# Post-norm decoder layer: cross attention in rounds of two pairs of key tiles, four products at a time

## The diff under test

`LATE` is how many pieces each cycle makes, `ORDER` is the order of the pieces, `LOWS` says behind which cycle VectorE makes the low part of a chunk, `PR` is the number of probability tiles. The scores stay one pair at a time. In even cycles no products are made, in odd cycles those of up to four tiles.

```diff
-PR = 4
+PR = 6
...
-LATE = (1, 1, 2, 2, 1, 1, 2, 2, 1, 1, 2, 2)
+LATE = (2, 1) * (CYCLES // 2)
...
-LOWS = {4: 2, 5: 6}
+LOWS = {4: 1, 5: 4}
...
-TERNARY_AT = (4, 5, 5, 6, 6, 9, 9, 10)
+TERNARY_AT = (5, 5, 6, 6, 7, 9, 9, 10)
...
-        ORDER = [(n, r) for n in range(CHUNKS) for r in ((*VALUES, 0, 1) if n < 2 else (0, 1, *VALUES))]
+        ORDER = [(n, r) for n in range(3) for r in ((*VALUES, 0, 1) if n < 2 else (0, 1, *VALUES))]
+        ORDER += [(3, 0), (3, 2), (3, 1), (4, 0), (3, 3), (3, 4), (4, 1), (3, 5), (4, 2), (5, 0), (4, 3), (4, 4),
+                  (5, 1), (4, 5), *((5, r) for r in VALUES)]
...
                 scores(c)
-                if c > 0:
-                    weigh(2 * c - 2)
-                    weigh(2 * c - 1)
+                if c % 2 == 1:
+                    for t in range(max(2 * c - 4, 0), 2 * c):
+                        weigh(t)
                 pieces(*between(c))
```

## The program it belongs to

```python
# x (16, 56, 256); ctx (16, 1500, 256); 16 heads of 16
x = _layernorm(x + self_attention(x))
# cross attention, the part that the change touches
q = proj(x, Wq, bq); k = proj(ctx, Wk, bk); v = proj(ctx, Wv, bv)
scores = einsum('bhsd,bhtd->bhst', q, k) / 4          # clipped to +-50, masked
probs = softmax(scores)
delta = (einsum('bhst,bhtd->bhsd', probs, v)) @ Wo.T + bo
x = _layernorm(x + layernorm(rs * delta) * ln_gamma + ln_beta)
# feed-forward with ternary weights
x = _layernorm(x + ffn(x))
```

## Baseline

| what | value |
| --- | --- |
| time, median of 3 runs | 102.80 us (102.79 to 102.85) |
| the profiled execution's own time | 102.78 us |
| span of its slowest core | 101.0 us (all cores 99.9 to 101.0) |
| granted TensorE clock, that core | 0.992 of full |
| busy: TensorE / VectorE / ScalarE | 91.8 / 62.8 / 56.9 us |
| the 12 cycles, first scores to last product | 36.25 us to about 81.6 us |
| L986, sum of magnitudes on VectorE | 0.68 us for one, 1.27 us for two in a row |
| L979, low part of a chunk on VectorE | 1.19 us |
| clip of the second pair ends | about 43.6 us |
| last products start after an idle time of | 0.26 us, ended by the copy of a value piece |

### One profiled run, no edit

One profiled execution on the slowest core, in us unless ns is written; L12 is line 12 of the kernel. 1 busy time (PEld: TensorE's weight loads), 2 busy tenths in 40 slices (PEclk: granted clock), 3 DMA queues, 4 the chain that ended last, 5 costly groups with the idle time before them and its releaser, 6 DMA issues.

```text
span 101.0 us, 3683 instructions; the slowest of 8 cores (99.9 to 101.0 us)
## 1 busy us (share of the span) xinstructions
PE 91.8 (91%) x1615; PEld 70.7 (70%) x1615; DVE 62.8 (62%) x153; ACT 56.9 (56%) x99; POOL 19.5 (19%) x25
## 2 busy tenths in 40 slices
PE   5999999999999997999999999999699899987900
PEld 2253668899887985889997799988499774435800
DVE  5106384982452605478748899988787555877661
ACT  4000293888467969866966886886666920017300
POOL 7982049340028300000000000000000000260020
PEclk9999999999999999999999999999999999999996
DMA  3979999999970000000000000000000000000001
GB/s 80 289 192 292 298 324 315 340 289 335 248 245 16 0 0 0 6 10 0 6 0 6 0 6 6 0 6 0 6 6 0 0 6 0 0 0 6 0 0 45
DMA packets 2879, 8.54 MB, mean 85 GB/s; under 512 B 447, under 2 KB 1071, under 8 KB 2608
## 3 DMA queue, kind: packets, MB, share of 16 engines
q1 hardware_dynamic: 2792, 8.25, 27.1%
q10 hardware_dynamic: 72, 0.06, 0.2%
HBM read 8.20 MB, written 0.11 MB: 82 GB/s over the span
## 4 chain that ended last, share of the span: by engine, by line
PE 74%; issue 10%; ACT 6%; POOL 4%; DVE 3%; POOLq 1%; DVEq 0%; ACTq 0%
PE SC L617 13%; PE SC L653 13%; PE SC L622 12%; PE A L676 10%; PE A L700 4%; PE A L622 4%; ACT P L849 3%; PE A L617 3%; PE SC L463 3%; POOL small L968 2%; PE SC L459 2%; PE A L521 1%; POOL wv_lo L933 1%; PE A L694 1%; PE A L688 1%
## 5 line engine op out<-in xcount | busy, mean ns | idle before, releaser
L849 ACT ACTIVATE P<-SC,mbias,mscale 125x896 f32<-125x896 f32 (+1 forms) x25 | 25.3, 1066 | 8.2 <-PE SC L653 8.2
L1155 DVE TENSOR_SCALAR P<-P 125x896 f32<-125x896 f32 (+1 forms) x25 | 15.1, 608 | 11.9 <-ACT P L849 11.8
L653 PE MATMUL SC<-qbd,kst 32*125 32x112 f32 x384 | 13.7, 279 | 1.5 <-ACT kst L811 0.8
L653 PEld LDWEIGHTS SC<-qbd,kst 32*125 32x125 f32 x384 | 11.6, 183 | 4.5 <-ACT P L849 1.9
L968 POOL TENSOR_TENSOR small<-small,neg_half 128x1 f32<-128x1 f32 x4 | 2.2, 554 | 60.2 <-DVE small L1219 52.5
L676 PE MATMUL A<-P,v 125*32 125x56 f32 x768 | 12.2, 214 | 0.3 <-ACT v L814 0.3
L676 PEld LDWEIGHTS A<-P,v 125*32 125x32 f32 x768 | 10.4, 110 | 1.6 <-issue 0.4
L811 ACT ACTIVATE kst<-SC,consts_sb 128x500 f32<-128x500 f32 x10 | 6.7, 678 | 2.9 <-PE SC L617 2.9
L814 ACT COPY v<-SC 125x256 f32<-125x256 f32 x18 | 6.4, 371 | 3.1 <-PE SC L622 2.8
L622 PE MATMUL SC<-wv_hi,chi 128*125 128x256 f32 x36 | 7.5, 300 | 0.0
L979 DVE TENSOR_TENSOR clo<-craw,chi 128x1000 fp32r<-128x1000 f32 x5 | 6.0, 1193 | 2.4 <-ACT chi L825 2.4
(11 more groups left out here) (198 smaller groups left out, 151.1 us busy)
## 6 DMA issues: line engine op xcount, KB each, us to landing
craw<-in_ctx_in SPq DMA_DIRECT2D x5, 500.0 KB, 9.9
up_raw<-in_w_up SPq DMA_DIRECT2D x1, 1024.0 KB, 13.1
down_raw<-in_w_down SPq DMA_DIRECT2D x1, 1024.0 KB, 14.1
rl<-in_rows_late SPq DMA_DIRECT2D x1, 640.0 KB, 9.7
first_sb<-in_first SPq DMA_DIRECT2D x1, 512.0 KB, 3.9
wo<-in_w_o SPq DMA_DIRECT2D x2, 256.0 KB, 10.0
half<-in_values SPq DMA_DIRECT2D x1, 506.0 KB, 7.7
wk_raw<-in_w_k SPq DMA_DIRECT2D x1, 256.0 KB, 8.7
```

The costliest lines, as they stand in the source:

```text
L653: mm = te.matmul(S[rg][0:CT, n:n + PAIR], kst[b][rows_g, r, CT * (i + h):CT * (i + h) + CT], qbd[rows_g, b, r, :, :], start=h == r == 0, s ...
L849: se.activation(o[:, g, :], S4[0:CT, g, n:n + HQ], ACT.Exp, bias=mbias[:, t:t + 1], scale=mscale[:, t:t + 1]).then_inc(p2_exp, 1)
L1155: ve.tensor_scalar(part, part, EXP_MAX, EXP_MIN, ALU.min, ALU.max).then_inc(p2_clip, 1)
```

## A guess before measuring

TensorE was taken to bound the cycles; minus 0.7, 0.8, 0.25 and 0.25, plus 0.6 and 0.5 to 0.7 (partly hidden) gave about minus 0.9 us: 101.9 us, 101.2 to 102.8 in 8 of 10 cases.

## Measured

The kernel now needs 2.4% more time.

The changed kernel takes 105.23 us (median of 4 runs, 104.74 to 105.88), the kernel before beside it 102.82 us (102.79 to 102.95): a ratio of 1.0236, 95% interval 1.0177 to 1.0294. Run again later, beside seven more runs of the kernel before, it was 105.34 against 103.17 us, ratio 1.0208 (1.0167 to 1.0249). The forecast was 101.9 us. These four runs lie 1.1 us apart and the four of the kernel before 0.16; but 19 later runs of the kernel before lie 1.2 us apart, so that the change widens the scatter is not shown.

The account below looks back on a forecast made before the run.

Parts of the forecast that it names:

- TensorE bounds the cycles, and its work there is only moved: In the cycles: scores of a pair 1.07 us, products of two tiles 0.92, two value pieces 1.61, one key piece 1.57.
- The waits of 0.72 and 0.77 us go: Cycle 0's added value piece fills 0.72 for first exponentials; last keys made by cycle 8 for cycle 10 remove 0.77.
- The low part of chunk 4 comes late, a wait of 0.5 to 0.7 us in cycle 2: Behind the second pair and two sums, it is ready near 46.0, needed near 45.3: about 0.7 us, summed as 0.5 to 0.7.
- About 0.6 us of waiting for exponentials in cycle 10: Cycle 10's two value pieces, 1.61 us, do not cover exponentials ending about 2.25 us after their scores.
- The prediction's way to a slower kernel: More even cycles end at the exponentials, 2.37 against 2.25 us: some 0.3 us in each of five, 103.2; slower 0.11.
- The end gains 0.25 us from one value piece fewer: At the end only one value piece, not two, waits behind the last exponentials, worth about 0.25 us.
- Six fewer entries into products save 0.1 to 0.5 us: Six entries into products are saved, each under 0.1 us: 0.1 to 0.5 us, counted as minus 0.25 in the sum.

## Looking back

### Why the prediction was wrong

**The main cause.** The change puts the products of four tiles one behind the other: 128 weight loads and 128 matmuls in about 1.8 us. TensorE's instructions come in blocks of 16 KB, 256 instructions, and on the slowest core of the profiled run the block that ends in the run of cycle 5 was used up 0.84 us before the next could be used, the one in cycle 11 0.98 us before. With a value piece put between the halves of each such run, and all else as it was, the kernel took 103.32 us (ratio to the kernel before 1.0038) in place of 105.3 us (1.0208 and 1.0236): breaking up the runs is worth about 1.9 us of a loss of 2.2 to 2.4. With 72 instructions more ahead of the cycles and the cycles themselves unchanged, both stalls left their cycles and one of 0.61 to 1.08 us came up in cycle 7, where counting in steps of 256 instructions had put it. In the traces of all the kernels with such runs, the distance from one stall of this kind to any other, counted in TensorE's instructions from the start of its program, is a multiple of 256, within one or two instructions. On the eight cores of the changed kernel the cycles take 47.2 to 47.7 us, of which 1.8 to 2.4 are such stalls; the remainder, 45.3 to 45.5 us, is what they took before (45.4). What the change gained elsewhere went into its new waits and the restarts behind the stalls.

Point by point:

- *TensorE bounds the cycles, and its work there is only moved.* Right: 92.3 us busy against 91.8. The step that failed is the one after it, the sum: it priced a run of four tiles at twice 0.92 us and took it for granted that TensorE is handed its instructions as fast as it can run them. In the kernel before nothing showed the limit, since 128 product instructions always had slow pieces and scores on both sides: in its cycles 256 instructions took 3.8 us or more, and there was no stall. In the changed kernel the blocks that end in the products of cycles 5 and 11 are used up in 2.1 us. It costs 0.84 + 0.98 us, and about 0.2 us more each time for the restart: the two broken runs need 1.99 us of busy time, whole ones mostly 1.71 to 1.78.
- *The waits of 0.72 and 0.77 us go.* Right, both are gone from the trace.
- *The low part of chunk 4 comes late, a wait of 0.5 to 0.7 us in cycle 2.* Right: forecast at 46.0 us, used at 45.97; 0.5 us of idle time. With two sums on VectorE moved behind it the next scores started at 46.63 us instead of 47.39, and the time was 104.30 us, 0.9 to 1.0 lower.
- *About 0.6 us of waiting for exponentials in cycle 10.* Right: 0.6 us, and no such wait in the other even cycles, where a key and a value piece cover them by a thin 0.1 us. The prediction's way to a slower kernel, that this margin would fail in more cycles (103.2 us), named the right side for the wrong reason.
- *The end gains 0.25 us from one value piece fewer.* Wrong: the last four tiles now stand ahead of that piece, so its copy comes later, and the last products wait for it in their middle (1.37 us for 64 matmuls; before, a wait of 0.26 and then 1.14). From the start of the last scores to the last product it takes 6.38 us with the stall of 0.98 and its restart, 5.17 in the kernel with 72 instructions more, which does not stall there, and 5.16 before: nothing gained. With the value piece between the halves it took 4.9 us on four of eight cores; so some of what that edit gave is this 0.25 us.
- *Six fewer entries into products save 0.1 to 0.5 us.* The mechanism is right, the count is off: 12 runs of products became 7, five fewer. A whole run of 128 takes 1.71 to 1.78 us and two of 64 take 1.84, so each saves 0.06 to 0.13 us where no stall takes it back. But it is this very speed that empties the instruction block.

With pieces between the products, the two sums moved, and two tiles each in cycles 10 and 11, the kernel took 102.95 us, 0.9981 of the kernel before (0.9953 to 1.0009). That removes each loss named here except short stalls, and still does not reach the forecast 101.9. On the slowest core of that run three stalls of 0.66, 0.32 and 0.30 us are left, 1.3 us in all. Two cores of the same run show none, and their cycles take 44.9 us against 45.4 before: 0.5 us gained, not the 0.9 that the forecast had hoped for. So the sum of the forecast was somewhat too high even without the stalls; which of its small terms is short was not separated.

The Trainium skill, page "Runtime: NRT & Kernel Launch", section "Instruction fetch mechanics", states that a sequencer's instructions are refilled in 16 KiB blocks of 256 and that crossing a block's end is "mostly hidden". The traces agree with the size (stalls in the changed kernel are five times 256 instructions apart, and 13 packets carry 0.21 MB); they do not agree that it is hidden when the block before is used up in 2.1 us. By the page alone the crossing costs about nothing, which is also what the forecast took it to cost.

### What to carry to other kernels

Count TensorE's instructions as well as their time: a small matmul is two, and a stretch in which 256 of them pass quickly may run out of instructions. Here blocks used up in 2.0 to 2.1 us stalled on every core, blocks of 2.6 to 3.3 us on some, and those of the kernel before, 3.8 us or more, on none. Keep slow matmuls among the fast ones, or shift the count, before grouping like with like; and suspect the end of a block behind an "issue" gap (idle time for which the profile knows no cause) in the midst of identical matmuls, at the same matmul on every core. A run that repeats at other offsets of 256 hits or misses by luck, so a change in the number of instructions far ahead can make a kernel slower or faster by a microsecond.

### What the runs showed of the hardware

- From the start of a block, as counted, to when the next can be used: in the changed kernel the block that ends in cycle 5 starts at about 55.4 us, some 17 weight loads and matmuls ahead of the end of the scores; its successor can be used at 58.33. That is 2.9 us, worked out as 2.1 us of running and 0.84 of stall. Over the eight cores of that run the stall in this place is 0.61 to 1.16 us, so it is 2.7 to 3.2 us. Over the stalls of all these kernels it is 2.4 to 3.8 us, but for the one of the last point below.
- On those eight cores the 16 KB packet of the next block is seen 0.3 to 0.8 us after the block's start and 2.2 to 2.9 us before the stall ends (56.1 and 58.33 us on the slowest). So the next block is asked for about when the one before it begins.
- The length of a stall varies from core to core and run to run, from 0.34 to 1.25 us at the same two places in one execution. As the slowest of eight cores sets the time, this may add to the scatter of the changed kernel; that was not tested.
- A block that takes longer to run stalls less, but is not always free of it: with a value piece inside, the block that ends in cycle 5 runs for about 3.0 us (0.47 of scores, 0.92, 0.90, 0.72), and its end cost 0.05 us on one core, 0.40 on another, and 0.66 us on a core of the kernel that has the pieces between, the sums moved and two tiles each in cycles 10 and 11, so a block can take 3.7 us to come. Smaller stalls of 0.1 to 0.6 us also turned up in scores behind a run of products.
- A short stall need not show as idle time, since the records of matmuls overlap. On the slowest core the products of cycle 3, in which a block ends after 78 matmuls, took 1.97 us in place of 1.71 and show no break; in a second execution of the same kernel one core shows a break of 0.15 us there. That block had run for over 5 us, so its length does not explain this stall; the packet of the next block is seen only about 2.7 us before it is needed. Why it came so late stays open.
